# Routed results of a mixture-of-experts layer added in memory: order of the tiles, scatters and shared weights of layer 1

## What was changed

The order becomes 16 shared tiles and then 39 routed ones. The 64 scatters go beside the shared tiles, 4 or 5 beside each of the first 14, first all of choice 0 and then all of choice 1. A row of the table is now 258 wide: 256 features, the token's number and the weight of the choice. The shared tiles' sums (input plus shared expert) are stored into a table `sums` in memory. A routed tile's result is multiplied by the weights that its rows carry, and GpSimd adds it into `sums` by two indirect transfers of 128 rows with `compute_op=ALU.add`, at the token numbers that the rows carry; each tile's pair waits for the pair before. Rows that no token filled carry numbers of spare rows behind the 4096 tokens. At the end four transfers copy `sums` to the output. The shared weights are loaded and their high parts made during the gate, the input read by the gate is kept as `acc` and not read twice, the gate's chain of small VectorE operations is rewritten, and the routed tiles' hidden parts are made as in the shared ones: high part on ScalarE, low part on VectorE, where before GpSimd made the low part.

```diff
-            for table in tables:
-                wide = table.rearrange("(p k r) d -> p k (r d)", p=P, r=1024 // D)
-                dma(wide, zero[:].rearrange("p (o n) -> p o n", o=1).to_broadcast([P, wide.shape[1], 1024])).then_inc(cleared, 16)
+            wide = tables[0].rearrange("(p k r) d -> p k (r d)", p=P, r=1024 // D)
+            dma(wide, zero[:].rearrange("p (o n) -> p o n", o=1).to_broadcast([P, wide.shape[1], 1024])).then_inc(cleared, 16)
+            sp.wait_ge(blank_set, 2)
+            wide = tables[1].rearrange("(j p t) d -> p j (t d)", p=P, t=RT)
+            dma(wide, blank[:].rearrange("p (o t) d -> p o (t d)", o=1).to_broadcast([P, wide.shape[1], RT * WIDE])).then_inc(cleared, 16)
...
-                nc.sync.dma_start(x[:, b], xv[:, b]).then_inc(x_load[par], 16)
+                nc.sync.dma_start(x[:, TB * b:TB * b + TB], xv[:, b]).then_inc(x_load[par], 16)
             pairs(batch)
+            for j in range(3):
+                view = ffn.shared_views[j]
+                nc.sync.dma_start(ffn.w_in[:, 0, j].rearrange("p (c f) -> p c f", c=view.shape[1]), view).then_inc(
+                    (ffn.w2_load if j == 2 else ffn.w_load)[0], 16)
...
+            nc.gpsimd.iota(z[:, :, D:D + 1].rearrange("p t o -> p (t o)").bitcast(I32), pattern=[[P, NT]], base=0,
+                           channel_multiplier=1).then_inc(numbered, 1)
...
+            act.wait_ge(ffn.w_load[0], 32)
+            for j in range(2):
+                nc.scalar.activation(ffn.w_high[:, 0, j], ffn.w_in[:, 0, j], ACT.Copy).then_inc(ffn.w_hi, 1)
+            act.wait_ge(ffn.w2_load[0], 16)
+            nc.scalar.activation(ffn.w_high[:, 0, 2], ffn.w_in[:, 0, 2], ACT.Copy).then_inc(ffn.w_hi, 1)
...
+                kept = z[:, :, D + 1:D + 2].rearrange("p t o -> p (t o)") if c == 0 else weight[:]
+                then(ve.tensor_scalar(kept, total[:], tg[:, 3:4], None, ALU.mult))
...
-            then(ve.memset(base[:, 0:1], 0.0))
-            for e in range(E1):
-                then(ve.tensor_tensor(ends[:, e:e + 1], base[:, e:e + 1], tiles_of[:, e:e + 1], ALU.add))
-                if e < E1 - 1:
-                    then(ve.tensor_copy(base[:, e + 1:e + 2], ends[:, e:e + 1]))
+            then(ve.tensor_tensor(ahead_tiles[:], ahead[:], mid_axis(tiles_of[:], E1), ALU.mult))
+            then(ve.tensor_reduce(base[:], ahead_tiles[:], AX.X, ALU.add))
+            then(ve.tensor_scalar(base_row[:], base[:], float(R1), None, ALU.mult))
+            then(ve.tensor_tensor(place[:], place[:], mid_axis(base_row[:], NT), ALU.add))
+            for c, hot in enumerate((one, two)):
+                then(ve.tensor_tensor(picked[:], hot[:], place[:], ALU.mult))
+                then(ve.tensor_reduce(rank[:], picked[:], AX.X, ALU.add))
+                then(ve.tensor_copy(rows[:, c, :], rank[:]))
+            then(ve.tensor_tensor(ends[:], base[:], tiles_of[:], ALU.add))
             then(ve.tensor_tensor(until[:], last_axis(numbers[:], E1), mid_axis(ends[:], NR), ALU.is_ge))
             then(ve.tensor_reduce(found[:], until[:], AX.X, ALU.add))
             then(ve.tensor_scalar(tile_expert[:], found[:], float(E1 - 1), None, ALU.min))
-            for c, hot in enumerate((one, two)):
-                then(ve.tensor_tensor(picked[:], hot[:], place[:], ALU.mult))
-                then(ve.tensor_reduce(rank[:], picked[:], AX.X, ALU.add))
-                then(ve.tensor_tensor(picked[:], hot[:], mid_axis(base[:], NT), ALU.mult))
-                then(ve.tensor_reduce(offset[:], picked[:], AX.X, ALU.add))
-                then(ve.scalar_tensor_tensor(rows[:, c, :], offset[:], float(R1), rank[:], ALU.mult, ALU.add))
...
-        NA = 10
-        GROUP = TB * TOP
+        NA = B * S // R1
+        SIDES = 6
         WN = DC * F1
-        w_in = sb("w_in", [P, 2, 3, WN])
-        w = [sb("w_hi", [P, 2, 3, WN], F32R), sb("w_lo", [P, 2, 3, WN], F32R)]
-        row_in = sb("row_in", [P, 2, RT, D])
+        w_in = ffn.w_in
+        w = [ffn.w_high, sb("w_lo", [P, 2, 3, WN], F32R)]
+        row_in = sb("row_in", [P, SIDES, RT, WIDE])
...
-            def load_rows(n, side):
+                return sp.value_load(tile_expert[0:1, j:j + 1], min_val=0, max_val=E1 - 1)
+            def load_rows(n):
                 j = n - NA
-                dma(row_in[:, side], in_v[:, j] if isinstance(j, int) else pick4(in_v, j)).then_inc(row_load[side], 16)
-            def store(n, side):
+                if j >= SIDES:
+                    sp.wait_ge(summed, 16 * RT * (j - SIDES + 1))
+                dma(row_in[:, j % SIDES].rearrange("p t d -> p (t d)"), in_v[:, j]).then_inc(row_load[n % 2], 16)
+            def keep(n):
                 sp.wait_ge(o_out, n + 1)
-                dma(out_v[:, n - NA] if isinstance(n, int) else pick4(out_v, n - NA), res[:, side]).then_inc(stored[side], 16)
-            def bring(n, side):
+                dma(sums_v[:, n], acc[:, tokens(n)]).then_inc(kept, 16)
+            def bring(n):
+                m = number(n)
                 e = expert(n - NA)
-                m = n - NA + 1
                 sp.wait_ge(w_lo, 2 * m - 4)
                 for j in range(2):
-                    load(1 - side, j, pick4(views[j], e))
+                    load(m % 2, j, pick4(views[j], e))
                 sp.wait_ge(t_full, n - 1)
-                load_rows(n, side)
+                load_rows(n)
                 sp.wait_ge(w2_lo, m - 1)
-                load(1 - side, 2, pick4(views[2], e))
-            for j in range(3):
-                load(0, j, shared_views[j])
-            for b in range(B):
-                dma(acc[:, TB * b:TB * b + TB], xv[:, b]).then_inc(x_load[b > 0], 16)
+                load(m % 2, 2, pick4(views[2], e))
             e = expert(0)
             for j in range(3):
                 load(1, j, pick4(views[j], e))
+            dma(blank_v, z[:, 0:RT, 0:D]).then_inc(kept, 16)
             e = expert(1)
             sp.wait_ge(first_lo, 2)
             for j in range(2):
                 load(0, j, pick4(views[j], e))
             sp.wait_ge(w2_lo, 1)
             load(0, 2, pick4(views[2], e))
+            for n in range(NA - 3):
+                keep(n)
             sp.wait_ge(scattered, 16 * TOP * NT)
-            load_rows(NA, 0)
-            load_rows(NA + 1, 1)
-            bring(NA + 2, 0)
-            with sp.Fori(0, (NR - 3) // 2) as i:
-                bring(2 * i + (NA + 3), 1)
-                store(2 * i + NA, 0)
-                bring(2 * i + (NA + 4), 0)
-                store(2 * i + (NA + 1), 1)
-            sp.wait_ge(w_lo, 2 * NR - 2)
-            for j in range(2):
-                load(0, j, shared_views[j])
-            store(FIRST - 3, 0)
-            sp.wait_ge(w2_lo, NR)
-            load(0, 2, shared_views[2])
-            store(FIRST - 2, 1)
-            store(FIRST - 1, 0)
-            for b in range(B - 1):
-                sp.wait_ge(added, GROUP * (b + 1))
-                dma(ov[:, b], acc[:, TB * b:TB * b + TB]).then_inc(out_stored, 16)
-            for t in range(TB):
-                sp.wait_ge(added, GROUP * (B - 1) + TOP * (t + 1))
-                dma(ov[:, B - 1, t:t + 1], acc[:, NT - TB + t:NT - TB + t + 1]).then_inc(out_stored, 16)
-            sp.wait_ge(out_stored, 16 * (B - 1 + TB))
+            load_rows(NA)
+            load_rows(NA + 1)
+            keep(NA - 3)
+            bring(NA + 2)
+            keep(NA - 2)
+            keep(NA - 1)
+            for n in range(NA + 3, LAST + 1):
+                bring(n)
+            sp.wait_ge(summed, 16 * RT * NR)
+            for i in range(0, B * S, B * S // 4):
+                part = slice(i, i + B * S // 4)
+                dma(out_rows[part].rearrange("(p r) d -> p (r d)", p=P), sums[part].rearrange("(p r) d -> p (r d)", p=P)).then_inc(out_stored, 16)
+            sp.wait_ge(out_stored, 16 * 4)
...
-            def hidden_low(n, f):
-                pool.wait_ge(g_ready, product(n, f))
-                nc.gpsimd.tensor_tensor(hT[1][:, n % 2, f], g[:, f], hT[0][:, n % 2, f].bitcast(F32), ALU.subtract).then_inc(h_out, 1)
-            def fetch(b):
-                if b >= 2:
-                    pool.wait_ge(added, GROUP * (b - 1))
-                for t in range(TB * b, TB * b + TB):
-                    for c in range(TOP):
-                        nc.gpsimd.indirect_dma_start(parts[:, b % 2, t % TB, c, :], None, rows_out,
-                                                     bass.IndirectOffsetOnAxis(ap=rows[:, c, t:t + 1], axis=0)).then_inc(
-                            fetched[b % 2] if b < B - 1 else last_fetched[t % TB], 16)
-            for i in range(NT):
-                for c in range(TOP):
-                    scatter(i, c)
-                if i in (NT // 4, NT // 2):
-                    low(1, i // (NT // 2))
-            for n in range(NA, FIRST):
-                for f in range(FT1):
-                    if f % 2 == 0:
-                        low(number(n + 1), f // 2)
-                    hidden_low(n, f)
```

(260 more changed lines are left out.)

32 lines of the change are left out of this document (8 added, 24 removed).

## The computation

```python
def _L1_ffn_ref(x, gate_w, gate_bias, w1, w2, w3, sw1, sw2, sw3):   # x: layer-normalised
    def _mlp(x, w1, w2, w3):
        h = jax.nn.silu(x @ w1.T) * (x @ w3.T)
        return h @ w2.T
    xt = x.reshape(-1, 256)                      # 4096 tokens
    scores = jax.nn.softmax(xt @ gate_w.T, axis=-1)          # 8 experts
    _, indices = jax.lax.top_k(scores + gate_bias, 2)
    weights = jnp.take_along_axis(scores, indices, axis=1)
    combine = (jax.nn.one_hot(indices, 8) * weights[..., None]).sum(axis=1)
    y = jnp.zeros_like(xt)
    for e in range(8):
        y = y + _mlp(xt, w1[e], w2[e], w3[e]) * combine[:, e:e + 1]
    return y + _mlp(xt, sw1, sw2, sw3)           # one shared expert, inner size 512
# x = x + tanh(g_ffn[1]) * _L1_ffn_ref(layernorm(x), ...)
```

## Where the time went without the edit

| what | value |
|---|---|
| median of three runs | 3286.59 us |
| the profiled execution: its time, its span | 3280.55 us, 3278.9 us |
| busy over the span: PE, DVE, ACT, POOL | 2992.5, 2166.0, 1764.9, 1361.6 us |
| first transpose of layer 1's expert tiles (z), last one | 2650.4 us, 3213.8 us |
| transposes of routed tiles (`m_row_in`) | 2798.8 us to 3143.9 us |
| `rows_in` scatters | 64, from 2651.2 us to 2740.1 us |
| `m_parts` fetches | 64, from 3166.0 us to 3272.4 us |
| `m_w_lo` on POOL | 2404 ns each, two per routed tile |
| store of zeros into `rows_in` at the kernel's start | 10240 KB in 37.5 us |

### Profiler output for the unedited kernel

How to read it: one execution, slowest core, us unless ns; L and a number is a source line. 1 busy time by engine, 2 the same in 40 slices (tenths; PEclk the granted TensorE clock), 3 DMA queues, 4 the chain that set the end, 5 groups by cost and what they waited for, 6 DMA issues and landing times. The chain is left out here.

```text
span 3278.9 us, 48512 instructions
## 1 busy us (share of the span) xinstructions
PE 2992.5 (91%) x18056; PEld 2417.1 (74%) x18056; DVE 2166.0 (66%) x3824; ACT 1764.9 (54%) x2746; POOL 1361.6 (42%) x1007
## 2 busy tenths in 40 slices
PE   6999999999999999999879779999999747999995
PEld 5888888888888888888779745555554446999984
DVE  5777777777777777776645567777776342666654
ACT  3555555555555555555445348888888412555541
POOL 2111111111111111111044348888877353799975
PEclk9999999999999999999989879999999867999997
DMA  8101010010101001000056354344431241477743
GB/s 261 33 10 33 10 39 11 14 36 17 30 14 36 11 16 33 10 22 7 34 186 219 122 170 120 117 120 121 122 98 34 65 165 66 155 232 231 232 148 122
DMA packets 211558, 288.91 MB, mean 88 GB/s; under 512 B 18451, under 2 KB 154290, under 8 KB 211344
## 3 DMA queue, kind: packets, MB, share of 16 engines
q1 hardware_dynamic: 200848, 257.12, 25.2%
q0 software_dynamic: 10496, 28.92, 2.6%
HBM read 204.38 MB, written 81.53 MB: 87 GB/s over the span
## 5 line engine op out<-in xcount | busy, mean ns | idle before, releaser
L301 POOL TENSOR_TENSOR a_w_stage<-a_w_stage,a_consts 128x256 f32<-128x256 f32 x64 | 39.5, 617 | 1231.2 <-PE a_scores L36 1197.0
L1657 POOL TENSOR_TENSOR c_pT_lo<-c_prob,c_pT_hi 128x1024 fp32r<-128x1024 f32 x192 | 456.3, 2383 | 113.7 <-ACT c_pT_hi L1740 109.6
L387 ACT ACTIVATE a_prob<-a_scores,a_neg_max 128x1024 f32<-128x1024 f32 x256 | 286.1, 1118 | 361.1 <-DVE a_neg_max L485 357.2
L485 DVE TENSOR_REDUCE a_neg_max<-a_scores 128x1 f32<-128x1024 f32 x256 | 310.1, 1211 | 108.6 <-PE a_scores L36 108.5
L380 ACT ACTIVATE a_pT_hi<-a_probT 128x512 fp32r<-128x512 f32 x512 | 279.1, 598 | 186.7 <-PE a_probT L724 186.6
L1852 DVE TENSOR_REDUCE c_neg_max<-c_max 128x2 f32<-128x1024 f32 x248 | 302.2, 1218 | 70.4 <-PE c_max L2085 69.2
L432 DVE TENSOR_TENSOR a_pT_lo<-a_probT,a_pT_hi 128x512 fp32r<-128x512 f32 x512 | 327.5, 681 | 20.8 <-ACT a_pT_hi L380 20.8
L1734 ACT ACTIVATE c_prob<-c_scores 128x1024 f32<-128x1024 f32 x256 | 261.1, 1020 | 71.0 <-PE c_scores L2096 67.8
L724 PE MATMUL a_probT<-k_ident,a_prob 128*128 128x128 f32 x2048 | 268.5, 273 | 17.6 <-DVE a_pT_lo L432 17.6
L34 PE MATMUL m_h<-m_rT_hi,m_w_hi 128*128 128x256 f32 x880 | 258.4, 294 | 17.4 <-issue 8.9
L36 PE MATMUL m_h<-m_rT_hi,m_w_lo 128*128 128x256 f32 x880 | 254.7, 289 | 11.4 <-issue 11.3
(11 more groups left out here) (337 smaller groups left out, 8660.9 us busy)
## 6 DMA issues: line engine op xcount, KB each, us to landing
m_w_in<-L_ffn_w_in SPq DMA_DIRECT2D x117, 512.0 KB
e_w_in<-L_ffn_w_in SPq DMA_DIRECT2D x32, 1024.0 KB, 7.6
qk_dram<-c_stage SPq DMA_DIRECT2D x64, 256.0 KB
c_q_rows<-qk_dram SPq DMA_DIRECT2D x32, 512.0 KB, 5.0
c_k_rows<-qk_dram SPq DMA_DIRECT2D x32, 512.0 KB, 5.6
rows_in_dram<-a_zero SPq DMA_DIRECT2D x1, 10240.0 KB, 37.5
m_row_in<-rows_in_dram SPq DMA_DIRECT2D x39, 256.0 KB, 5.2
rows_out_dram<-m_res SPq DMA_DIRECT2D x39, 256.0 KB, 4.1
```

The costliest lines, as they stand in the source:

```text
L387: a(prob[:, qt, :], ps_s[:, qt % 2, :], ACT.Exp, bias=neg_max[:, qt:qt + 1], accum_out=row_sum[:, par, qt:qt + 1]).then_inc(exp_done, 1)
L485: ve.tensor_reduce(neg_max[:, qt:qt + 1], ps_s[:, qt % 2, :], AX.X, ALU.max, negate=True).then_inc(max_done, 1)
L1657: g.tensor_tensor(flat(pT[1][:, kt - 1]), flat(prob[:, kt]), flat(pT[0][:, kt - 1]).bitcast(F32), ALU.subtract).then_inc(lo_pool, 1)
```

## On the chip

The edit saved 2.7% of the run time.

The changed kernel takes 3195.14 us, median of four runs (3194.62 to 3198.03), against 3286.31 us for the kernel before beside it; the ratio is 0.9728 (95% interval 0.9715 to 0.9740). The medians lie 91 us apart; by the ratio it is 89 us. The forecast was 3214 us, range 3185 to 3246.

What follows compares the result with a forecast made beforehand. TensorE was taken to bound the last 630 us whenever fed. Savings 35 + 30 - 10 + 6 + 3 + 8 = 72 us, from 3286.6 to 3214.6; predicted 3214 us, range 3185 to 3246.

Steps and rivals of the forecast that it cites:

- TensorE bounds these stages and falls behind only beside bursts of indirect transfers: Last 630 us: TensorE bounds the kernel whenever fed, 9.07 us per tile, and loses time in two stretches beside indirect transfers.
- both losses: About 53 us lost from 2660 to 2798.91 us beside scatters, and 32 from 3152.77 to 3246.70 us beside fetches.
- the low clock: Named as part cause of the two losses; clock 0.59 from 2690 to 2740 us, no separate size given.
- 35 of the 53 us come back: Shared tiles: spreading the 64 scatters over 14 of 16 tiles, 4 or 5 beside each, recovers 35 of 53 us lost.
- 30 of the 32 come back: Stretch from 3152.77 us to the last product: removing the 64 fetches recovers 30 of the 32 us lost.
- The adds cost 0.25 us in each of 39 tiles, 10 us: Routed tiles: two adding scatters beside each cost 0.25 us per tile, 10 us in all.
- The feared chain of waits: Each adding scatter waits for the one before; at 12 us per routed tile about 3319 us; chance of slower 0.06.
- The 6 us for the shared weights split beside the gate: Before the first product: splitting the shared weights beside the gate saves about 6 of 9.60 us.
- the 3 us for its shorter chain: In the gate: fewer small DVE (VectorE) operations save about 3 us.
- The tail becomes 24 us, 8 us less: The 32.20 us tail becomes a result, two adds and a 4 MB copy inside the memory, estimated 24 us.
- the supply of instructions: Both losses put down to indirect transfers slowing the supply of PE's (TensorE's) instructions, and in part to the low clock.

## Afterwards

### Why the prediction was right, and which terms were off

The measured 3195 us lie within the forecast range, 19 us below the point of 3214. The main cause of the gain is that long unbroken trains of indirect transfers by GpSimd no longer run beside TensorE. The kernel before had two such stretches: 64 scatters beside ten shared tiles, and 64 fetches beside the last six. The changed one paces the scatters in groups of 4 or 5 and has no fetches. With the pacing waits alone taken out, the changed kernel took 3243.7 us, 49 more, and with the same trains as plain stores by GpSimd 3181.9 us. With its fetches alone made plain loads by SyncE of the same bytes, the kernel before took 3235.9 us, 48 less than the 3283.5 us it took beside that run. The two stretches together were worth 72 us between first and last product, of 85.5 in the traces.

Point by point, against the forecast:

- The step that TensorE bounds these stages and falls behind only beside bursts of indirect transfers was right. Its gaps stand as "issue" in the chain, with nothing that the profile shows to wait for, and a kernel that issues the trains unpaced has them inside both trains (PE busy 18.08 us of 40 and 15.65 of 34).
- The forecast put both losses "in part" down to the low clock. The clock adds to a loss and does not begin it: in the gap of the changed kernel PE was busy for only 1.47 of 3 us while the granted clock was still 1.00, and the clock fell to 0.50 behind that. Behind the gap, at 0.50 from 2747 to 2750 us, PE was busy all the time and started 14 matmuls in 3 us, where it starts 25 at 1.00.
- "35 of the 53 us come back" from spreading the scatters was too little. From the first product to the first routed transposes there are 15.5 tiles, 141 us at the routed tiles' 9.07 us each, and they took 150.5; so some 10 us stay lost and 43 came back. I had taken part of the loss for a matter of number, and it is one of unbroken length: groups of 4 or 5 cost PE nothing that shows. The 10 us left are nearly all one train of 15 scatters, which the wait for the second weights had formed; with that train broken into eight and smaller groups the shared tiles took 145.0 us in place of 153.6.
- "30 of the 32 come back" by removing the fetches was right, 2 us too little: they are gone, and with plain loads in their place in the kernel before the stretch of the last six shared tiles took 64.0 us in place of 93.9.
- "The adds cost 0.25 us in each of 39 tiles, 10 us" was too much. With the adds left out 38 routed tiles took 343.3 us in place of 346.2, so 3 us for all of them. They come in pairs with GpSimd's subtractions of 2.4 us each between them, the pattern that does not starve PE. The feared chain of waits (3319 us, if a tile took 12 us by it) does not bind beside a tile: from the start of a pair's first issue to the landing of its second add pass 5.6 us (3159.86 to 3165.44 us), and a tile has 9.
- The 6 us for the shared weights split beside the gate and the 3 us for its shorter chain were right: 6.4 and 3.5.
- "The tail becomes 24 us, 8 us less" missed a wait. It took 26.9, 5.3 less. The last pair of adds waits for the pair before and starts 6.1 us after the last product, and the copy takes 15.3 us from its first issue. Without the adds the tail was 16.4 us. The Trainium skill, in "DMA: Bandwidth & Descriptors", section "Anatomy of one DMA — SWDGE (gpsimd) path", puts the fixed cost of a GpSimd transfer at about 2.0 us, most of it the confirmation that the data has landed. The trace agrees for what follows the issue, 2.1 us; GpSimd's issue of an add takes 1.55 us before that, so that 3.67 us pass from the start of the second add's issue to its landing. In a chain of waits the whole counts, with two issues for each tile.

The sum, then: 43 for the scatters, 32 for the fetches, 3 given back by the routed tiles and the last one and a half (38 x 0.04 us and 2 us), 6.4 + 3.5 for the gate, 5.3 for the tail, and 1.4 given back since the gate began later: 86 us, against 85.5 in the traces. The forecast had 72. It lay high mostly by two doubts: 18 us still to be lost beside the spread scatters where 10 were, and 10 us for the adds where 3 were. The rest of the 19 us is that the timed medians lie 91 us apart and the two profiled spans 85.5.

What is not shown is how an indirect train holds up TensorE. I had put the loss down to the supply of instructions, and "issue" says only that no semaphore was awaited. The Trainium skill, in "Runtime: NRT & Kernel Launch", section "Instruction fetch mechanics", says that instructions are refilled in blocks of 16 KiB, 256 instructions, at a cost mostly hidden. The trace agrees on the block: the kernel before has 137 packets and 2.24 MB in the instruction queue, 16.4 KB each.

Instruction packets that come late do not fit the gaps. In the kernel with the pacing waits taken out one packet of 16.4 KB came at 2660.4 us and the next at 2706.1 us, with 111 matmuls started between them, and at full pace 121 to 131 lie between two packets. So none was due in the starved stretch (2663.7 to 2696.8 us), yet PE started its matmuls one by one, in gaps of 0.70, 1.4, 2.1 or 2.8 us. ScalarE, meanwhile, started two operations 0.28 us apart (at 2675.0 us). What holds up the single instruction of TensorE stays open.

### What to carry to other kernels

Keep indirect transfers of GpSimd beside busy TensorE work in groups of four or five with a pause between them, paced by a semaphore of the work itself; the same number in two long trains cost 49 us here. Eight in a row is the border here: once it cost 2 us of TensorE's time and a low clock behind it, once 1 us, once nothing. Where an order or a weight is awaited in the middle of such a series, look at what piles up behind the wait: it forms the train that the pacing was to avoid. Transfers that need no row numbers belong on plain issues, which did no harm with 32 in a row, and a series of adds that wait for each other shows its price at the end, behind the last product.

### What the runs showed of the hardware

I had not expected the onset. With 15 scatters in a row from 2724.5 us PE kept its full pace of 25 matmuls in 3 us until 2732 us, some seven transfers, and then started 4 to 8 in 3 us until 2746 us, 2.4 us after the last one. Seven trains in four kernels show this onset: PE kept its pace for 7 to 13 us of the train, that is six to ten transfers and 62 to 83 matmuls. Where a long train followed another after only 2.4 us, PE lost its pace again within four transfers (2702.9 to 2707.6 us of the kernel before). With eight scatters in a row a gap of 6 us opened after about seven, beside two trains of eight fetches PE stayed busy, and groups of 4 or 5 opened no gap.

Nor had I expected that plain stores of GpSimd are free of it: with 64 of them, in the same queue and with the same bytes, the kernel took 3181.9 us, where as many scatters in the same trains took 3243.7. An add in memory was cheap beside the tiles: 1550 ns of GpSimd for each, against 973 for a plain scatter, and a landing within about 4 us.
